# A graph layer on one core: the identity added after the transposes, raw buffers taken as they come free, other places for issues, and whole-row loads in two halves

## The edit

The identity is added by GpSimd to the transposed blocks in the pool, not to the raw buffer, and TensorE waits for it where the block lies on the diagonal; the degree gets its 1.0 when it is copied out of PSUM. A load takes the raw buffer that came free first, not the next in turn. A far load becomes two transfers of 64 partitions, one from SP and one from ScalarE, which now waits for the free buffer for these loads too. In the planner, a kept run that does not fit into the pool (three blocks of allowance) is held back while far loads are left; transposes may pass one whose pool blocks are not free; the second copy of x is asked for at the gather of its strip, the store is placed 3 us after its add, and projection, gather and add wait for what they depend on in place of a fixed 6 us pace. The price of a kept load goes from 1.06 to 1.12.

```diff
 BACKLOG = 40
+ROOM = 3
...
 US_FOLD, US_MIX, US_DEGREE, US_SCALE = 1.8, 0.9, 0.4, 2.4
+US_X, US_STORE, US_STORE_LAG, US_EYE = 4.5, 4.0, 3.0, 2.4
...
         self.number = None
+        self.turned = 0
...
         packet = 4 * P * self.width
-        return (1.06 if self.kept else 1.0) * P * 4 * self.elements / packet * (packet / 27200 + 0.018) / 16
+        return (1.12 if self.kept else 1.0) * P * 4 * self.elements / packet * (packet / 27200 + 0.018) / 16
...
         raw_free_at = [0.0] * RAW
+        raw_order = [0.0] * RAW
+        self.slots = []
...
         run, part, g = None, 0, 0
-        finish_at = fetched_at = 0.0
-        stored_at, hidden_at = [], []
-        fins_added = 0
+        fetched_at = total_free = aux_free = 0.0
+        stored_at, x_at, wants_x, hidden_at = [], [], [], []
...
             later.append((at, "raw", (n, what)))
+            raw_order[self.slots[n]] = max(raw_order[self.slots[n]], t + 0.01)
...
+        def may(what):
+            if what == "gather":
+                return total_free <= t
+            if what == "project":
+                return aux_free <= t
+            if what == "add":
+                return len(x_at) > len(stored_at) and x_at[len(stored_at)] + US_X <= t
+            return True
...
             for k, job in enumerate(jobs):
-                if job[0] <= t:
+                if job[0] <= t and may(job[2]):
...
                     n, what = x[2]
-                    raw_busy[n % RAW].discard(what)
-                    if not raw_busy[n % RAW]:
-                        raw_busy[n % RAW] = None
-                        raw_free_at[n % RAW] = t
+                    raw_busy[self.slots[n]].discard(what)
+                    if not raw_busy[self.slots[n]]:
+                        raw_busy[self.slots[n]] = None
+                        raw_free_at[self.slots[n]] = t
...
                     to_turn.append(n)
-                    if self.loads[n][0].strip in self.loads[n][0].columns:
-                        put(t, "eye", n)
...
-            if dma <= t and raw_busy[len(self.loads) % RAW] is None:
+            if wants_x and (len(x_at) < 2 or len(stored_at) > len(x_at) - 2 and stored_at[len(x_at) - 2] + US_STORE <= t):
+                x_at.append(t)
+                put(t, "again_x", wants_x.pop(0))
+            if dma <= t and None in raw_busy:
...
                     free += [(again, r) for r in again if known(r)]
+                    queued = {id(r): r for r in [self.loads[n][0] for n in to_turn] + [self.loads[x[1]][0] for x in flight]
+                              if r.kept and r.homes is None}
+                    room = pool_owner.count(None) + ROOM - sum(r.width for r in queued.values())
+                    if g < G and far[g]:
+                        free = [x for x in free if x[1].width <= room]
...
                     n = len(self.loads)
-                    fetched_at = max(fetched_at, raw_free_at[n % RAW])
+                    slot = min((k for k in range(RAW) if raw_busy[k] is None), key=lambda k: raw_free_at[k])
+                    self.slots.append(slot)
+                    fetched_at = max(fetched_at, raw_order[slot])
+                    raw_order[slot] = 0.0
...
                     dma = max(dma, t - step) + run.us()
-                    if run.kept:
-                        act = max(act, t - step) + US_ISSUE
-                    raw_busy[n % RAW] = {k for k, on in (("turn", run.kept), ("sum", run.summed)) if on}
+                    act = max(act, t - step) + (US_ISSUE if run.kept else US_ISSUE / 2)
+                    raw_busy[slot] = {k for k, on in (("turn", run.kept), ("sum", run.summed)) if on}
...
                 job = pick(dve_jobs)
-                n = to_turn[0] if to_turn else None
-                r = self.loads[n][0] if to_turn else None
-                if r is not None and r.homes is None:
-                    spare = [k for k in range(POOL) if pool_owner[k] is None]
-                    if len(spare) >= r.width:
-                        fits = [k for k in spare if all(k + c in spare for c in range(r.width))]
-                        r.homes = [fits[0] + c for c in range(r.width)] if fits else spare[:r.width]
-                        for k in r.homes:
-                            pool_owner[k] = r
+                spare = [k for k in range(POOL) if pool_owner[k] is None]
+                n = ([m for m in to_turn if self.loads[m][0].homes is not None or self.loads[m][0].width <= len(spare)]
+                     + [None])[0]
+                r = None if n is None else self.loads[n][0]
+                if r is not None and r.homes is None and not job:
+                    fits = [k for k in spare if all(k + c in spare for c in range(r.width))]
+                    r.homes = [fits[0] + c for c in range(r.width)] if fits else spare[:r.width]
+                    for k in r.homes:
+                        pool_owner[k] = r
...
                     if what == "add":
-                        stored_at[fins_added] = max([dve + 0.3] + stored_at[fins_added - 1:fins_added])
-                        put(stored_at[fins_added], "store", arg)
-                        fins_added += 1
+                        aux_free = dve + 0.3
+                        stored_at.append(dve + US_STORE_LAG)
+                        put(stored_at[-1], "store", arg)
...
                         if what == "gather":
-                            finish_at = max(dve + 1.0, finish_at + 6.0)
-                            pe_jobs.append((finish_at, 2.0, "project", s["row"]))
-                elif r is not None and r.homes is not None:
+                            total_free = float("inf")
+                            wants_x.append(s["row"])
+                            pe_jobs.append((dve + 1.0, 2.0, "project", s["row"]))
+                elif r is not None:
...
                     dve = max(dve, t - step) + 0.17 + r.width * B / 960
-                    to_turn.pop(0)
+                    to_turn.remove(n)
                     done(n, "turn", dve)
-                    if self.loads[n][1] == NQ - 1:
-                        waiting += [(r, c, dve + US_TURN_LAG) for c in r.columns]
+                    r.turned += 1
+                    if r.turned == NQ:
+                        if r.strip in r.columns:
+                            put(dve, "eye", r)
+                        waiting += [(r, c, dve + US_TURN_LAG + (US_EYE if c == r.strip else 0.0)) for c in r.columns]
...
                     elif what == "finish":
-                        put(max([t - 4.0] + [at + 0.01 for at in stored_at[-2:-1]]), "again_x", arg)
                         dve_jobs.append((act + 0.3, 0.8, "add", arg))
-                        stored_at.append(act + 5.0)
...
                     else:
+                        aux_free = float("inf")
+                        total_free = pe
...
+        slots = plan.slots
+        uses, former = [], []
+        for n, k in enumerate(slots):
+            uses.append(slots[:n].count(k))
+            former.append(max((m for m in range(n) if slots[m] == k), default=None))
...
         def raw_there(eng, n):
-            eng.wait_ge(raw_in[n % RAW], 16 * NQ * (n // RAW + 1))
-            if n in eye_no:
-                eng.wait_ge(eye_added, eye_no[n])
+            eng.wait_ge(raw_in[slots[n]], 16 * NQ * (uses[n] + 1))
...
         def raw_free(eng, n):
-            m = n - RAW
+            m = former[n]
...
             for q in quadrants:
-                to = raw[n % RAW][Q * q:Q * (q + 1), 0:run.elements].rearrange("r (u e) -> r u e", u=SUB)
-                eng.dma_start(to, adj_v[run.strip, part, q][:, :, first:past]).then_inc(raw_in[n % RAW], 16)
-        def load_rows(eng, n):
+                to = raw[slots[n]][Q * q:Q * (q + 1), 0:run.elements].rearrange("r (u e) -> r u e", u=SUB)
+                eng.dma_start(to, adj_v[run.strip, part, q][:, :, first:past]).then_inc(raw_in[slots[n]], 16)
+        def load_rows(eng, n, half):
...
             first, past = run.first * P, (run.first + run.width) * P
-            to = raw[n % RAW][:, 0:run.elements].rearrange("p (q e) -> p q e", q=together)
-            eng.dma_start(to, adj_rows[run.strip, a][:, q:q + together, first:past]).then_inc(raw_in[n % RAW], 16 * NQ)
+            rows = slice(half * P // 2, (half + 1) * P // 2)
+            to = raw[slots[n]][rows, 0:run.elements].rearrange("p (q e) -> p q e", q=together)
+            eng.dma_start(to, adj_rows[run.strip, a][rows, q:q + together, first:past]).then_inc(raw_in[slots[n]], 32)
...
             run = loads[n][0]
-            return raw[n % RAW][:, 0:run.elements].rearrange("p (u e) -> p u e", u=run.splits)
+            return raw[slots[n]][:, 0:run.elements].rearrange("p (u e) -> p u e", u=run.splits)
...
                     else:
-                        load_rows(sp, e[1])
+                        load_rows(sp, e[1], 0)
...
                 if e[0] == "eye":
-                    n = e[1]
-                    run, a = loads[n]
```

(23 more changed lines are left out.)

## What the kernel has to compute

```python
def layer(x, adj, W):
    h = jnp.maximum(_layernorm(x, axis=-1), 0.0)
    A_hat = adj + jnp.eye(8192)
    d_inv_sqrt = jnp.sum(A_hat, axis=1) ** (-0.5)
    A_norm = d_inv_sqrt[:, None] * A_hat * d_inv_sqrt[None, :]
    return x + jax.nn.relu(A_norm @ (h @ W.T))
```

## The kernel as it stood

| what | value |
| --- | --- |
| time, median of 3 runs | 1289.77 us (1289.35 to 1293.38) |
| time of the profiled execution | 1290.41 us |
| its span in the profile | 1288.6 us |
| TensorE matmuls busy | 962.9 us (75%) |
| VectorE busy | 716.8 us (56%) |
| ScalarE busy | 635.3 us (49%) |
| GpSimd busy | 108.8 us (8%) |
| time of the DMA packets, as a share of 16 engines' span | 97.2% on SP's and ScalarE's queues |
| bytes moved | 368.92 MB, mean 286 GB/s |

### Its profile

How to read it: one execution, slowest core, us unless ns; L and a number is a source line. 1 busy time by engine, 2 the same in 40 slices (tenths; PEclk the granted TensorE clock), 3 DMA queues, 4 the chain that set the end, 5 groups by cost and what they waited for, 6 DMA issues and landing times. The chain is left out here.

```text
span 1288.6 us, 11205 instructions
## 1 busy us (share of the span) xinstructions
PE 962.9 (75%) x2305; PEld 427.1 (33%) x2305; DVE 716.8 (56%) x985; ACT 635.3 (49%) x1729; POOL 108.8 (8%) x327
## 2 busy tenths in 40 slices
PE   0203536699895647889988997999994969689697
PEld 0001212244342213334433443344441434334243
DVE  0331551777762545587846766878563746266621
ACT  7777876676566577776455445803465010000001
POOL 0211211000001212100021122002100000000000
PEclk9957668799997878989988998999997989899999
DMA  9999999999998899999999999999999997997932
GB/s 366 364 335 375 353 348 345 323 293 304 243 261 261 266 332 355 330 339 316 303 280 314 288 312 286 334 341 312 251 235 228 280 254 205 247 220 213 295 88 58
DMA packets 226900, 368.92 MB, mean 286 GB/s; under 512 B 23952, under 2 KB 95760, under 8 KB 226832
## 3 DMA queue, kind: packets, MB, share of 16 engines
q1 hardware_dynamic: 136976, 231.86, 59.7%
q10 hardware_dynamic: 89856, 136.35, 37.4%
HBM read 363.92 MB, written 4.19 MB: 286 GB/s over the span
## 5 line engine op out<-in xcount | busy, mean ns | idle before, releaser
L767 PE MATMUL acc<-pool,S 128*128 128x512 f32 x2048 | 941.4, 621 | 190.2 <-DVE pool L656 156.2
L656 DVE STREAM_TRANSPOSE pool<-raw 128x512 f32<-128x512 f32 (+3 forms) x672 | 605.6, 958 | 314.1 <-POOL raw L555 137.9
L767 PEld LDWEIGHTS acc<-pool,S 128*128 128x128 f32 x2048 | 405.4, 200 | 703.8 <-issue 665.2
L608 ACT ACTIVATE total<-raw 128x512 bf16<-128x512 f32 (+3 forms) x676 | 396.7, 588 | 280.4 <-POOL raw L555 117.0
L608 ACT ACTIVATE raw<-raw 128x1280 f32<-128x1280 f32 (+7 forms) x116 | 160.3, 1382 | 80.1 <-DMA raw<-adj 56.6
L627 ACT ACTIVATE aux<-aux,factor 128x128 f32<-128x128 f32 x64 | 17.8, 341 | 267.9 <-PE aux L792 137.5
L608 ACT ACTIVATION_READ_ACCUMULATOR total<-raw 128x1 f32 x676 | 126.2, 187 | 0.0
L555 POOL TENSOR_TENSOR raw<-raw,ident 128x32 f32<-128x32 f32 x256 | 56.1, 251 | 685.3 <-DMA raw<-adj 685.3
L782 PE MATMUL aux<-near_sum,same_row 128*32 128x4 f32 x128 | 4.1, 188 | 86.9 <-DVE near_sum L708 86.9
L792 PE MATMUL aux<-wT,total 128*128 128x128 f32 x128 | 22.1, 327 | 40.4 <-DVE total L737 27.0
L663 DVE TENSOR_REDUCE lower_sums<-raw 128x4 f32<-128x2048 f32 x11 | 25.1, 2279 | 26.5 <-DMA raw<-adj 26.5
(11 more groups left out here) (27 smaller groups left out, 88.4 us busy)
## 6 DMA issues: line engine op xcount, KB each, us to landing
raw<-adj SPq DMA_DIRECT2D x436, 256.0 KB
raw<-adj ACTq DMA_DIRECT2D x432, 256.0 KB
raw<-adj SPq DMA_DIRECT2D x28, 768.0 KB
raw<-adj SPq DMA_DIRECT2D x32, 640.0 KB
raw<-adj SPq DMA_DIRECT2D x12, 1024.0 KB
raw<-adj SPq DMA_DIRECT2D x16, 704.0 KB
raw<-adj SPq DMA_DIRECT2D x56, 192.0 KB
raw<-adj ACTq DMA_DIRECT2D x56, 192.0 KB
```

Of the source, the lines that this page charges most:

```text
L608: nc.scalar.activation(to, rows_of(n)[:, u], ACT.Copy, accum_out=sum_home(n)[:, u:u + 1]).then_inc(act_summed, 1)
L656: last = nc.vector.transpose(to, of)
L767: last = nc.tensor.matmul(acc[s["bank"]][:], S[:, j, t, :], pool_t[:, SUB * home + t].rearrange("p m r -> p (m r)"), start=k == s["begin"] ...
```

## Expected

The prediction took DMA to bound most of the kernel, but not the end from 1000 us on. Its terms summed as 1289.8 - 23 (end) - 8 (identity) + 4 (ScalarE's issues and waits) = 1263 us, range 1225 to 1297.

## Measured

Run time went up by 3.1%.

The change takes 1331.61 us (median, 1328.07 to 1332.10) against 1289.83 us: ratio 1.0312, 95% interval 1.0286 to 1.0338.

A forecast was written before the change was run, and what follows sets the result against it.

The forecast's parts named there:

- The cost of the halves, 4 us: Whole-row loads: 116 ScalarE issues and waits for a free buffer ahead of its sums, charged 4 us.
- The way to a slower kernel: First 250 us: ScalarE's buffer wait delays buffer-freeing sums, a tenth lost, end gains nothing; about 1315 us; slower had chance 0.22.
- The early stage, bound by DMA at a share of 0.98: First 100 us, 350 GB/s: DMA is at its limit, so an engine that stops waiting gains little.
- The end, 23 us: From 1000 us on: SP's 78 us of stands at stores hold back reloads; about half of TensorE's 46.2 us idle goes.
- The identity, 8 us: Raw buffers: VectorE's 137.9 us and ScalarE's 117.0 us of waits go, mostly hidden behind DMA; estimated gain 8 us.
- The gains, 23 + 8 = 31 us: Whole kernel: 23 us from TensorE's idle time at the end plus 8 us from moving the identity off raw buffers.

## Looking back

### Why the prediction was wrong

The main cause: a whole-row load as two transfers, one into partitions 0 to 63 and one into 64 to 127, makes the DMA engines write more slowly. Their 6144-byte packets took 384 ns on average, where those of one transfer of 128 partitions took 251 ns in the kernel before, and the first 200 us moved 269 GB/s in place of 355. With this alone undone the same kernel took 1257.1 us, 2.7% faster than before; with this alone done to the kernel before it took 1378.5 us, 6.6% slower.

Point by point:

- **The cost of the halves, 4 us**, charged for an issue and a wait that every whole-row load now costs ScalarE. This step failed. The term was priced by the issuing engine, and what the transfer does to the writing side was not in the sum. The halves cost 75 us: ratio 1.0312 with them, 0.9729 without, of 1290 us. The issuing engine was cheap beside that: with halves cut by columns, so that both engines issue but every transfer writes all 128 partitions, the kernel took 1266.8 us, about 10 us over the whole loads.
- **The way to a slower kernel.** The prediction named a rival in which ScalarE's wait for a buffer stands ahead of its own sums and the early stage loses a tenth of 250 us: 1315 us. The place was right, the mechanism was not: with the column halves ScalarE still waits there (its idle time behind its own sums of whole-row loads is 26.9 us in the first 200 us, in the kernel after 7.7), and that kernel is fast. The early loss came from slower packets while the DMA share stayed at 1.00. That 1315 came near the measured 1332 is luck: the rival's loss was 25 us with no gain elsewhere, the measured one 75 us with a gain of 35.
- **The early stage, bound by DMA at a share of 0.98**, so that an engine that stops waiting there gains little. The runs bear this out for the identity (below). But the sum had no term for a fall of the rate at that share. A share near 1 says that packets are under way, not how long each takes: at 1.00 the first 200 us moved 355 GB/s before and 269 after.
- **The end, 23 us**, half of TensorE's 46.2 us of idle time from 1000 us on, from SP standing less at the stores. This step failed too. The new places of the second copy of x and of the stores, alone, cut SP's stands at the stores from 78 to 42.7 us (24.0 + 18.7), and the kernel took 1292.7 us, ratio 1.002; TensorE's idle time from 1000 us on was still 42.7 us. Nearly half of SP's stands went, and on the kernel before that was worth nothing.
- **The identity, 8 us.** Moved alone it measured 1287.8 us (ratio 0.9973, interval 0.9935 to 1.0012), no clear gain; moved back, with whole loads and everything else new, 1260.7 us against 1257.1. VectorE's 137.9 us of waits for GpSimd were gone, and its waits for DMA grew from 65.3 to 229.0 us: the wait only changed its name. That most of it hides behind DMA was right.
- **The gains, 23 + 8 = 31 us.** Without the halves they came out as 35 us (1291.9 against 1257.1). That the two are close is luck, since neither gain came by itself. No part tried alone brings more than about 12 us (the free buffers, 1278.8 us). With the identity and the end in their new places (1284.2 us), either the free buffers (1262.0) or the planner's other rules on pool room, passing and prices (1255.0) bring most of it. Where it shows is the DMA rate: from 900 to 1000 us 306 GB/s in place of 239 at the same DMA share, with a 2048-byte packet at 111 ns in place of 140. There the bytes of the two issuers' queues, which write opposite 64 partitions, differ by 4% in steps of 2 us, before by 44%. That this evenness shortens the packets is argued, not shown. For it speaks that dealing the quarters so that both issuers alternate between the sides took the kernel with whole loads from 1257.1 us to 1366 or more. Against it as the whole cause speaks the kernel after: in its first 200 us the two queues differ by only 14% (packets of 512 bytes and more), and its packets are slow.

That the writing side is what the halves crowd was shown by choosing rows and partitions apart (the row sums then land in wrong rows, the traffic is the same): the matrix's lower and upper rows written to even and odd partitions took 1278.2 us; even and odd rows written to the lower and upper partitions took 1331.4 us.

This bears on the Trainium skill, page "SBUF — State Buffer", section "Door 1: The DMA port swizzle". It says that partitions 0 to 63 reach only half of the DMA ports into SBUF, and the upper 64 the other half. The trace agrees: with both halves issued by SP one after the other, the first 100 us moved 232 GB/s against 352 for whole loads. That the ports are the reason is the page's account; no run here looks at a port. In its section "Can I just issue two DMAs to hit both halves?" the page of the Trainium skill also says that only one transfer spanning all 128 partitions reaches all ports. For the lower and the upper half the runs agree (266 GB/s from two issuers), but two transfers of 64 even and 64 odd partitions moved 332 GB/s, so a rate near that of whole loads does not need 128 partitions in one transfer. The measurement decides.

The Trainium skill, page "DMA: Bandwidth & Descriptors", section "Rules for kernel authors", advises against two transfers to disjoint partition halves, since they share the same engines. The 75 us here agree with the advice. They are more than two transfers cost when only the partitions differ: the even and odd halves cost 23 us (1280.1 against 1257.1).

Open: why the transfer of partitions 32 to 95 from SP was slow too (369 ns for 6144 bytes, 1350.5 us), although it lies on both sides; beside it ScalarE's 0 to 31 and 96 to 127 lie on one side each. Open as well: why quarters of 32 partitions, dealt to the same sides by the same issuers, are not slowed as the halves are (2048-byte packets took 100 ns in the first 100 us with halves and without). Shorter packets do not explain it: halves with packets of half the length took 1371.9 us. Which planner rule evens the queues out was not found; the planner's other rules alone, and the end's old places beside all the other parts, were not tried.

### What to carry to other kernels

Price a split of a transfer by the partitions that each piece writes, before the engine that issues it. If a load must be split, cut it by columns, so that each piece keeps its 128 partitions (1266.8 us here, with halves 1331.6), and try the split alone. When the DMA share is near 1, read the rate and the time of one packet beside it; this kernel was bound by DMA and still lost a quarter of its early rate (355 to 269 GB/s). The time that an in-order queue stands at a semaphore, however long, promises no gain until a run shows that something waited for what stood behind them.

### What was not expected of the hardware

- Two halves from one issuer (232 GB/s, 1407.3 us) are slower than from two (266 GB/s, 1331.6 us).
- Even and odd partitions as two transfers run at 332 GB/s, lower and upper at 266, with the same rows, bytes and issuers.
- Which issuer loads which quarter of SBUF moved the kernel with whole far loads from 1257.1 to 1462.4 us, with no byte or transfer added.
